# A recurrent cell and a four-stage integrator: the third stage's cubic share is added by TensorE in float32

**Profiler page.** One profiled execution on the slowest core, in us unless ns is written; L12 is line 12 of the kernel. 1 busy time (PEld: TensorE's weight loads), 2 busy tenths in 40 slices (PEclk: granted clock), 3 DMA queues, 4 the chain that ended last, 5 costly groups with the idle time before them and its releaser, 6 DMA issues.

```text
span 163.0 us, 10691 instructions
## 1 busy us (share of the span) xinstructions
PE 135.2 (83%) x4098; PEld 123.6 (76%) x4098; DVE 151.6 (93%) x944; ACT 113.5 (70%) x635; POOL 82.7 (51%) x262
## 2 busy tenths in 40 slices
PE   0168698999898999999989998998899999998642
PEld 0158688888888888888888888887888888898431
DVE  0799899999999999999999999999999999999973
ACT  3794677677776767677776867676777767676650
POOL 5042465655555555655556454555455555555440
PEclk9999959755955865675595576598585567559555
DMA  4940000000000000000010000000000000000000
GB/s 147 414 172 4 8 4 20 6 6 20 4 22 6 16 4 20 6 6 20 6 22 4 16 4 22 4 6 20 8 20 4 18 4 20 6 6 20 4 18 16
DMA packets 5570, 4.70 MB, mean 29 GB/s; under 512 B 4496, under 2 KB 4752, under 8 KB 5520
## 3 DMA queue, kind: packets, MB, share of 16 engines
q1 hardware_dynamic: 5376, 3.87, 7.5%
q10 hardware_dynamic: 144, 0.16, 0.3%
HBM read 2.98 MB, written 1.05 MB: 25 GB/s over the span
## 4 chain that ended last, share of the span: by engine, by line
PE 48%; DVE 24%; ACT 18%; issue 6%; DMA 3%; DVEq 0%
PE ps_c_first L295 21%; ACT t L471 10%; PE ps_c_other L295 10%; DVE ps_q_odd L623 7%; PE ps_i L295 5%; DVE ps_q_even L623 5%; ACT sp L461 5%; PE ps_z L295 5%; PE ps_r L295 4%; DVE p L815 3%; DMA small<-small_dram 3%; DVE cub L623 3%; ACT sq L474 2%; DVE whh L623 1%; DVE wih L623 1%
## 5 line engine op out<-in xcount | busy, mean ns | idle before, releaser
L295 PE MATMUL ps_c_first<-t,cp 128*128 128x32 bf16 (+1 forms) x768 | 34.6, 187 | 12.2 <-ACT t L471 9.8
L295 PEld LDWEIGHTS ps_c_first<-t,cp 128*128 128x128 f16 x768 | 28.0, 103 | 18.2 <-ACT t L471 14.6
L295 PE MATMUL ps_c_other<-t,cp 128*128 128x32 bf16 (+1 forms) x768 | 34.6, 187 | 4.3 <-ACT t L471 2.6
L295 PEld LDWEIGHTS ps_c_other<-t,cp 128*128 128x128 f16 x768 | 28.0, 103 | 9.3 <-ACT t L471 5.6
L627 DVE TENSOR_TENSOR t<-t 128x64 f16<-128x64 f32 x128 | 29.0, 227 | 2.3 <-ACT t L471 0.9
L227 POOL TENSOR_TENSOR base_d<-sp,drive 128x64 f32<-128x64 f32 x62 | 18.6, 322 | 22.1 <-DVE t L627 22.1
L471 ACT ACTIVATE t<-ps_q_odd 128x64 f32<-128x64 f32 x64 | 14.3, 224 | 15.6 <-DVE ps_q_odd L623 13.7
L461 ACT ACTIVATE sp<-p 128x64 f32<-128x64 f32 x64 | 15.7, 247 | 10.1 <-DVE p L815 10.0
L295 PE MATMUL ps_r<-xhl,wih 128*128 128x32 f16 x384 | 15.2, 183 | 8.1 <-DVE wih L623 8.1
L295 PE MATMUL ps_r<-h,whh 128*128 128x32 f16 x384 | 20.5, 186 | 0.5 <-DVE whh L623 0.3
L232 POOL TENSOR_TENSOR base_q<-sq,base_d 128x64 f32<-128x64 f32 x62 | 20.0, 322 | 1.6 <-ACT sq L461 0.9
(11 more groups left out here) (102 smaller groups left out, 405.9 us busy)
## 6 DMA issues: line engine op xcount, KB each, us to landing
out_dram<-outb SPq DMA_DIRECT2D x15, 64.0 KB, 1.6
x<-x_dram SPq DMA_DIRECT2D x1, 896.0 KB, 7.1
wih<-wih_dram SPq DMA_DIRECT2D x2, 384.0 KB, 4.2
whh<-whh_dram SPq DMA_DIRECT2D x2, 384.0 KB, 5.3
coup<-coup_dram SPq DMA_DIRECT2D x1, 256.0 KB, 5.9
small<-small_dram ACTq DMA_DIRECT2D x1, 161.0 KB, 4.1
x<-x_dram SPq DMA_DIRECT2D x1, 64.0 KB, 5.4
out_dram<-outb SPq DMA_DIRECT2D x2, 32.0 KB, 1.5
```

Of the source, the lines that this page charges most:

```text
L295: return pe.matmul(ps[:, half * B : (half + 1) * B], w[:, k, tile * P : (tile + 1) * P], mov, start=start, stop=True, skip_group_check=True)
```

**Old kernel.**

- time, median of 3 runs: 165.25 us (164.99 to 165.28)
- the profiled execution: 164.72 us, span 163.0 us
- granted TensorE clock, mean: 0.688
- busy share of the span: PE, VectorE, ScalarE, GpSimd: 83%, 93%, 70%, 51%
- chain that ended last: PE, VectorE, ScalarE, issue: 48%, 24%, 18%, 6%

**Reference program.**

```python
# GRU, per time step
r = sigmoid(i_r + h_r); z = sigmoid(i_z + h_z); n = tanh(i_n + r * h_n)
h = (1 - z) * n + z * h
# integrator, per time step, the drive is x + GRU output
def _derivative(q, p, drive, coupling, bias):
    dq = q - q ** 3 / 3.0 - p + drive + tanh(q) @ coupling.T + bias
    dp = 0.08 * (q + 0.7 - 0.8 * p)
    return dq, dp
dq1, dp1 = _derivative(q, p, ...)
dq2, dp2 = _derivative(q + 0.5 * DT * dq1, p + 0.5 * DT * dp1, ...)
dq3, dp3 = _derivative(q + 0.5 * DT * dq2, p + 0.5 * DT * dp2, ...)
dq4, dp4 = _derivative(q + DT * dq3, p + DT * dp3, ...)
q = clip(q + DT / 6 * (dq1 + 2 * dq2 + 2 * dq3 + dq4), -20, 20)   # p likewise
```

**Modification.** In stage s = 2 the closing sum on VectorE is dropped. In its place TensorE adds one float32 product of the cubic share (`cub`, 128 x 64) with a 128 x 128 matrix, minus the identity, to the accumulator behind the 12 coupling products. The accumulator then holds the fourth point times `U` = 256 / DT, and tanh, square, cube and recovery of the fourth stage read it there and undo the scale. The cube of stage 2 is issued one VectorE instruction earlier. GpSimd builds the matrix at the start.

```diff
+U = UNIT[2]
...
+        minus_one = sb("minus_one", [P, P])
...
-        q1, q2, q3 = ps_q_odd[:, 0:W], ps_q_even[:, 0:W], ps_q_odd[:, 0:W]
+        q1, q2, q3_u = ps_q_odd[:, 0:W], ps_q_even[:, 0:W], ps_first[:, 0:W]
...
+            pool.memset(minus_one[:, :], -1.0).then_inc(ones, 1)
+            pool.wait_ge(ones, 3)
+            pool.affine_select(minus_one[:, :], minus_one[:, :], pattern=[[-1, P]], base=0, channel_multiplier=1,
+                               compare_op=ALU.is_equal, fill=0.0).then_inc(picked, 1)
...
-                        coupling_lo(ps_c[s]).then_inc(c_ready[s], 1)
+                        last_product = coupling_lo(ps_c[s])
+                        if s == 2:
+                            pe.wait_ge(cub_ready[s], i)
+                            if first:
+                                pe.wait_ge(picked, 5)
+                            last_product = pe.matmul(ps_c[s][:, 0:W], minus_one[:, :], cub[:, :], start=False, stop=True,
+                                                     skip_group_check=True)
+                        last_product.then_inc(c_ready[s], 1)
...
-            def tanh(s, point):
-                act.activation(t[:, :], point, ACT.Tanh).then_inc(t_ready[s], 1)
+            def tanh(s, point, unit=1.0):
+                act.activation(t[:, :], point, ACT.Tanh, scale=1.0 / unit).then_inc(t_ready[s], 1)
...
-                act.activation(out_, point, ACT.Square, scale=(STEP[s] / 3) ** 0.5).then_inc(sq_ready[s], 1)
+
+                scale = [(STEP[0] / 3) ** 0.5, (STEP[1] / 3) ** 0.5, (U * STEP[2] / 3) ** 0.5, (STEP[3] / (3 * U)) ** 0.5 / U][s]
+                act.activation(out_, point, ACT.Square, scale=scale).then_inc(sq_ready[s], 1)
...
-                act.wait_ge(q_ready[3], i)
-                tanh(3, q3)
-                square(3, q3, sq[:, :])
+                act.wait_ge(c_ready[2], i)
+                tanh(3, q3_u, U)
+                square(3, q3_u, sq[:, :])
...
-                stt(cub[:, :], square, SELF[s], point, ALU.subtract, ALU.mult).then_inc(cub_ready[s], 1)
+                self_share = [SELF[0], SELF[1], U * SELF[2], SELF[3] / U][s]
+                stt(cub[:, :], square, self_share, point, ALU.subtract, ALU.mult).then_inc(cub_ready[s], 1)
...
-            def recovery(r, i, point, before, before_ready, dst, dst_ready):
+            def recovery(r, i, point, before, before_ready, dst, dst_ready, unit=1.0):
                 dve.wait_ge(before_ready, i)
-                stt(dst, point, P_OF_Q[r], before, ALU.mult, ALU.add).then_inc(dst_ready, 1)
+                stt(dst, point, P_OF_Q[r] / unit, before, ALU.mult, ALU.add).then_inc(dst_ready, 1)
...
                 tanh_rest(2, i)
+                cube(2, i, sq[:, :], q2)
                 dve.wait_ge(base_q_ready[3], i)
                 stt(base31[:, :], q1, BASE_OF_Q[3][1], base_q[3][:, :]).then_inc(base31_ready, 1)
-                cube(2, i, sq[:, :], q2)
...
-                advance(2, i, q3, q_ready[3])
...
-                    recovery(3, i, q3, pacc[2][:, :], pacc_ready[2], praw, praw_ready)
+                    recovery(3, i, q3_u, pacc[2][:, :], pacc_ready[2], praw, praw_ready, U)
...
-                cube(3, i, sq[:, :], q3)
+                cube(3, i, sq[:, :], q3_u)
```

**Effect.** The kernel now needs 2.9% more time.

| | before | changed |
|---|---|---|
| time, median of 4 runs each | 165.12 us (164.82 to 165.28) | 169.93 us (169.25 to 170.10) |
| ratio | | 1.0286 (95% interval 1.0252 to 1.0320) |
| the profiled execution | 164.72 us, span 163.0 us | 170.1 us, span 168.3 us |
| granted TensorE clock, mean | 0.688 | 0.862 |

The account below looks back on a forecast made before the run. TensorE's order was taken to bind in the third stage: 0.27 us for the product less 0.12 us won, over 28 steps, adds 4.2 us to 165.25, giving 169.4 us; stated prediction 169.3 us, range 165.2 to 173.5.

Parts of the forecast that it names:

- TensorE would be free 0.10 to 0.14 us before the tanh lets it go on, so at most 0.12 us a step can be won: Third stage of a middle step: TensorE finishes its 24 hidden-state products, then idles until the tanh; this caps the gain.
- The product occupies 0.27 us: TensorE, ahead of the 24 hidden-state products: eight pitches, 0.22 us, taken as 0.27 us with weight loads that aren't hidden.
- Net cost 0.15 us in each of 28 steps: Steps 3 to 30: 0.27 us of product occupancy less 0.12 us that can be won, 4.2 us in all.
- The last two steps lose nothing: Last two steps, without hidden-state products: 0.27 us lost to the product against 0.27 us won from the removed sum.
- If the product occupied only 0.055 us, the kernel would take 163.4 us: Strongest opposing case: product takes two pitches, each of 28 steps gains 0.065 us; chance of faster by over 0.2%: 0.20.

**Why the prediction was right.**

The prediction was 169.3 us (its own sum, 165.25 + 4.2, gives 169.45), and 169.93 us was measured. It named the place and the direction rightly: TensorE pays for the product ahead of the 24 hidden-state products. That the number came so close is in part luck, as it depends on how many steps were granted the lower clock, which the prediction didn't ask.

The main cause of the slowdown is the float32 product itself: what it occupies of TensorE, and at the lower clock also how late it ends. The changed kernel takes 169.93 us; with the same product in bfloat16 and all else alike it took 161.04 us, under the 165.12 us of the kernel before (164.54 us on the chip of that run).

- "TensorE would be free 0.10 to 0.14 us before the tanh lets it go on, so at most 0.12 us a step can be won": right as to who waits for whom. With 12 of the 24 products left out of the kernel before, it took 164.50 us against 164.54: the sum and the tanh set the start of the fourth coupling, TensorE's products didn't. With the change TensorE's order sets it: the fourth coupling follows the last hidden-state product without a gap, at 83.41 us in a step whose tanh was done at 83.22.
- "The product occupies 0.27 us": exact at 2.4 GHz (82.53 to 82.80), but 0.48 us at 1.2 GHz (106.75 to 107.23). This is the term that was too simple. The kernel before has the same step time at both levels, 4.51 to 4.57 us, since matmuls of 32 columns follow each other at 0.025 us at 2.4 GHz and 0.027 us at 1.2 GHz, so that nothing in its trace showed how a larger product would scale. The changed kernel takes 4.58 us a step at 2.4 GHz and 4.92 us at 1.2 GHz.
- "Net cost 0.15 us in each of 28 steps": between the third and the fourth coupling it is just that at 2.4 GHz, 1.27 against 1.12 us. But 0.08 us of it comes back in the fourth stage, which the prediction didn't see. The way from the fourth coupling to the next first one shrank from 1.13 to 1.05 us, because the coupling now starts so late that VectorE's low part of the tanh is there in time: it is finished 0.08 us behind the coupling's start instead of 0.21 us, and the coupling's 12 products take 0.45 us instead of 0.53. It is the lateness and not VectorE's lighter load: with the sum kept and an idle float32 product on TensorE the way is 1.05 us too, and with the sum gone but 12 hidden-state products fewer it is 1.14 us. What is left is 0.03 to 0.07 us at 2.4 GHz and about 0.36 us at 1.2 GHz. The two misses nearly cancelled: steps 3 to 30 together became 4.2 us longer in the profiled execution, as forecast, but with 19 steps at about 0.04 us and 9 at about 0.36 us. By the same figures, 28 steps at 2.4 GHz would have lost about 1.1 us and 28 at 1.2 GHz about 10 us, which is beyond the stated range (both are estimates). In that total are also a few gaps of 0.1 to 0.6 us that TensorE shows in both traces, some of them under "issue"; they were not looked into.
- "The last two steps lose nothing": wrong at 1.2 GHz. In the last step the fourth coupling starts 1.40 us behind the third instead of 1.14 us, though no hidden-state products stand between them: there the product's own end, 0.69 us from its start, holds up the tanh. The prediction had set the 0.27 us that the product occupies against the 0.27 us of the sum; what counts there is the time to its end. The first two steps, which it left out, lost 0.5 us together and the last two 0.7 us, of 5.3 us in the profiled execution. Of the 0.7 us, 0.24 us lie in the second stage of step 31, where VectorE works late behind a gap of its own; its cause stays open.
- "If the product occupied only 0.055 us, the kernel would take 163.4 us", a gain of 1.8 us: the bfloat16 product occupies 0.04 us, and the kernel takes 161.04 us against 164.54, a gain of 3.5 us. The side was right; the gain of the fourth stage (1.06 us from the fourth coupling to the next first one, instead of 1.13) was missing, some 0.07 us x 28 = 2.0 us, which makes up the difference.

Occupancy and late end are not two costs that add up, since the fourth coupling waits for both. With the sum kept and a float32 product behind the coupling that nobody waits for, a step at 1.2 GHz took 4.89 us; with the change but 12 hidden-state products fewer, it took 4.82 us; with both costs, as in the changed kernel, 4.92 us. At 2.4 GHz the three are 4.54, 4.54 (one step) and 4.58 us. Which level a step runs at decides far more than which of the two costs is taken away. A product that meets the lower level can be told by its length, 0.62 to 0.69 us from first start to last end instead of 0.41 to 0.43 us at 2.4 GHz (a few lie between); counting the long ones in each trace (7 of 30, 13 of 32 and 29 of 32) puts the three kernels in the order of their times, 167.06, 169.93 and 172.12 us. The mean granted clock alone wouldn't: it was 0.854 in the first and 0.862 in the second. There is one trace of each kernel, so how these counts vary from run to run isn't known.

The Trainium skill, FP8 and Floating Point Precision, TensorE Precision Notes, gives true FP32 four passes through the array. The records here show two matmuls of 64 columns for each product, and 0.27 us of occupancy at 2.4 GHz against 0.04 us for the bfloat16 product, so more than four times as much; no run here shows the passes themselves. The Trainium skill, TensorE: Matmul & The Clock Gate, Weight-path perf modes, says that the fast weight load applies only to inputs that aren't FP32; the trace agrees, with a median load of 189 ns for the float32 matrix against 96 ns for the same matrix in bfloat16.

**What to carry to other kernels.**

Before moving an addition from VectorE to TensorE, compare two things. One is the time that TensorE stands still between its last product and the one that waits, here 0.10 to 0.14 us, with what the new product occupies of it. The other is the latency of what is removed with the time from the new product's start to its end: where TensorE's order was out of the way, this path cost nothing at 2.4 GHz and 0.26 us a step at 1.2 GHz. A float32 product is a poor carrier of such an addition: 0.27 to 0.48 us for 64 columns here, against 0.04 us in half precision, with which the same change gained 2.2% (161.04 against 164.54 us). Whether the cubic share, or a split of it in two half-precision parts, can be added so within a given accuracy is another question; the split wasn't tried.

**What the runs showed of the hardware.**

A kernel's step time can be indifferent to the granted clock while its matmuls are short and VectorE and ScalarE set the pace (4.51 to 4.57 us at either level), and become sensitive with one larger product (4.58 and 4.92 us). With the bfloat16 product, where TensorE's order also sets a part of the step, it was 4.35 us at 2.4 GHz and 4.46 us at 1.2 GHz. The level that was granted moved with the kernel, and not in the way that helps: 0.69 in the kernel before, 0.86 in the changed one, 0.85 both with the bfloat16 product and with the sum kept beside an idle float32 product, and 0.61 in the changed one with 12 short products fewer in a step. That last kernel was 2.2 us slower than the changed one (172.12 against 169.93 us; 3.0 us by the ratios to the kernel before, measured beside each), though each of its steps was faster at the same level (4.54 against 4.58 us, 4.82 against about 4.91 us). The same 12 products taken out of the kernel before left its mean clock at 0.68 in the profiled execution, so the runs don't show what moved the level.
